# Edge-slot work on GpSimd, one block ahead of a flag, one pair compare, and wider dense sums in a graph layer with an expert layer

### Which function is being tuned?

```python
y = layernorm(x)
msgs = y[src] * edge_weight[:, None]
agg = segment_sum(msgs, dst, 3125)
x = x + agg @ weight                       # graph layer
z = layernorm(x)[None]
# router on the mean of z over the nodes; top 2 of 8 experts
h = gelu(einsum('nd,edf->enf', z, W1) + b1)       # 512 hidden
y = einsum('enf,efd->end', h, W2) + b2
x = x + layernorm(weighted_sum(y) + z) * gamma + beta
```

### Which lines change?

The casts of edge records and the arithmetic of edge slots go from ScalarE and VectorE to GpSimd, and the order of loads and of small work among the y blocks is changed to fit. The seven banks of block 0 (one-hots, products, laying out) are placed ahead of the flag; the flag is set in the midst of them, and gathered chunks are summed from step 7 (counted from 0) instead of 4. `pair_hot` becomes one compare against a combined index, and the edge weight is applied by ScalarE as the scale of its copy into `lo_hot`, one tile at a time. A block's row of the adjacency matrix takes 128 columns instead of 125. In dense blocks one product of 512 columns (high matrix by both parts of y) and one of 256 replace three of 256; their two halves are added by VectorE in `make_x1`.

```diff
-FIRST_CHUNK_SLOT = 4
+FIRST_CHUNK_SLOT = 7
+ADJ_PITCH = 128
...
-            adj = sb1("adj", [P, 2, 2, blocks, BLK], F32R)
+            adj = sb1("adj", [P, 2, 2, blocks, ADJ_PITCH], F32R)
...
 # GpSimd, among its lookups
+            def cast_edges(g):
+                n = groups[g][2]
+                pool.wait_ge(edge_in[g], 16)
+                pool.tensor_copy(e_f[0:n, g, :, :], e_raw[0:n, g, :, 0:2].rearrange("p e f -> p f e")).then_inc(edge_cast, 1)
+            def place_dense(g):
...
+                pool.tensor_scalar(found_t[:, at], d_away[:, at], float((TILE // 2 + 1) ** 2), 1024.0, ALU.is_ge,
+                                   ALU.mult).then_inc(away_set, 1)
...
+                pool.tensor_tensor(d_pair[:, at], d_rel[:, at], found_t[:, at], ALU.add).then_inc(placed, 1)
+            def place_sparse(g):
...
+            def check_sparse():
...
 # ScalarE, set_lo
-                act.copy(lo_hot[:, u % 3, 0:n, :].rearrange("p t l -> p l t"), lo_bf[:, u % 3, :, 0:n]).then_inc(lo_set, 1)
+                for t in range(n):
+                    at = TILES * (u // BANKS) + BANK * (u % BANKS) + t
+                    a = act.activation(lo_hot[:, u % 3, t, :], lo_bf[:, u % 3, :, t], ACT.Copy, scale=d_wgt[:, at:at + 1])
+                a.then_inc(lo_set, 1)
...
 # ScalarE, behind the y blocks
             for u in range(AHEAD):
                 set_lo(u)
+            act.wait_ge(x_turned, blocks)
+            act.wait_ge(n_stat, 2 * len(batches))
+            for s in range(BANKS):
+                lay_bank(s)
+                set_lo(s + AHEAD)
             act.wait_ge(flag_set, 1)
...
 # TensorE, sum_dense
-                    for n, (a, y) in enumerate(((0, 0), (0, 1), (1, 0))):
-                        mm = pe.matmul(ps_d[i % 2][0:BLK, 0:dim], adj[0:BLK, i % 2, a, b, :], y_rows[0:BLK, b, y, :],
-                                       start=(b == 0 and n == 0), stop=(b == blocks - 1 and n == 2))
+                    pe.matmul(ps_d[i % 2][0:BLK, :], adj[0:BLK, i % 2, 0, b, 0:BLK],
+                              y_rows[0:BLK, b, :, :].rearrange("p h d -> p (h d)"), start=(b == 0), stop=False,
+                              skip_group_check=True)
+                    mm = pe.matmul(ps_d[i % 2][0:BLK, 0:dim], adj[0:BLK, i % 2, 1, b, 0:BLK], y_rows[0:BLK, b, 0, :],
+                                   start=False, stop=(b == blocks - 1), skip_group_check=True)
...
 # TensorE, behind the y blocks
+            for s in range(BANKS):
+                map_bank(s)
+                if s == 2:
...
             pe.wait_ge(flag_set, 1)
...
-                for s in range(steps + DRAIN):
+                for s in range(BANKS, steps + DRAIN):
...
 # VectorE, make_hots
-                if m == 0:
-                    own = slice(TILES * i, TILES * i + TILES)
-                    dve.tensor_tensor(rel_hot[:, :, :], blk_row[:, 0:TILE, :],
...
-                dve.tensor_tensor(pair_hot[:, u % 3, 0:n, :, :],
-                                  blk_hot[:, i % 2, :, own].rearrange("p k t -> p t k").unsqueeze(3).to_broadcast(
-                                      [P, n, blocks, TILE]),
...
+                dve.tensor_tensor(pair_hot[:, u % 3, 0:n, :], iota_b[:, :].unsqueeze(1).to_broadcast([P, n, BLK]),
+                                  d_pair[:, at].unsqueeze(2).to_broadcast([P, n, BLK]), ALU.is_equal).then_inc(hot_made, 1)
...
 # VectorE, make_x1
+                if wide:
+                    dve.tensor_tensor(at, at, ps_d[n % 2][0:BLK, dim:2 * dim], ALU.add).then_inc(x1_half, 1)
+                    dve.wait_ge(x1_half, n + 1)
                 dve.tensor_tensor(at, at, sums, ALU.add).then_inc(x1_made, 1)
...
 # VectorE, behind the y blocks
+            for s in range(BANKS):
+                make_hots(s + AHEAD)
+                if s == 0:
+                    count_found()
+                if s in window_at:
+                    dve.wait_ge(win_zero, 1)
+                    dve.wait_ge(placed, 2)
+                    make_window(window_at[s])
+                lay_low(s)
+                if s == BANKS - 2:
+                    set_flag()
```

More of the change, by code:

```diff
@@ L39 @@
 X_FIRST = 2
+ADJ_PITCH = 128
+ZERO_PART = 7
 SPAN_TILES = 3
@@ L165, in gnn_moe @@
             lo_hot = sb1("lo_hot", [P, 3, BANK, BLK])
[L166 to L169, removed]
+            pair_hot = sb1("pair_hot", [P, 3, BANK, BLK])
             win_hot = sb1("win_hot", [P, HALF_WIN, WIN])
@@ L177, in gnn_moe @@
             d_blk = sb1("d_blk", [P, tiles_all], BF16)
-            d_rel = sb1("d_rel", [P, tiles_all], BF16)
+            d_pair = sb1("d_pair", [P, tiles_all], BF16)
             d_raw = sb1("d_raw", [P, 3, tiles_all])
@@ L189, in gnn_moe @@
             found_sum = sb1("found_sum", [P, 1])
-            e_f = sb1("e_f", [P, 2, 2, P])
             iota_i = sb1("iota_i", [P, BLK], I32)
+            iota_b = sb1("iota_b", [P, BLK], BF16)
             lo_row = sb1("lo_row", [P, BLK, BANK], BF16)
-            blk_row = sb1("blk_row", [P, blocks, TILES], BF16)
             side_i = sb1("side_i", [P, 1 + 3 + 6], I32)
@@ L243, in gnn_moe @@
                 e_raw = shared(at, "e_raw", [P, NGR, P, 3], I32)
+                e_f = shared(at, "e_f", [P, NGR, 2, P])
                 seg_i = shared(at, "seg_i", [P, NGR, SEARCH], I32)
@@ L248, in gnn_moe @@
                 tile_f = shared(at, "tile_f", [P, tiles_all])
+                d_rel = shared(at, "d_rel", [P, tiles_all])
+                d_away = shared(at, "d_away", [P, tiles_all])
                 found_t = shared(at, "found_t", [P, tiles_all])
                 found_u = shared(at, "found_u", [P, chunks_all])
-            adj = sb1("adj", [P, 2, 2, blocks, BLK], F32R)
+            adj = sb1("adj", [P, 2, 2, blocks, ADJ_PITCH], F32R)
         zt = sb("zt", [P, blocks, 2, KD, PAD], F32R)
@@ L304, in gnn_moe @@
         rows_set = sem("rows_set")
+        away_set, checked = sem("away_set"), sem("checked")
         floored = sem("floored")
@@ L324, in gnn_moe @@
         x1_in = [sem(f"x1_in{q}") for q in range(spans + 1)]
-        x1_made = sem("x1_made")
+        x1_half, x1_made = sem("x1_half"), sem("x1_made")
         t_stat, t_rooted, t_scaled = sem("t_stat"), sem("t_rooted"), sem("t_scaled")
@@ L381, in _ @@
             load_rows(X_FIRST, 5, x_in[0])
-            sp.wait_ge(x_turned, 1)
             load_rows(5, 10, x_in[1])
-            sp.wait_ge(x_turned, 5)
+            sp.wait_ge(x_turned, 3)
             load_rows(10, 15, x_in[2])
+            sp.wait_ge(x_turned, 8)
+            load_rows(15, 20, x_in[3])
             store_rows(0, 5)
[L387 to L390, removed]
+            sp.wait_ge(x_turned, 13)
             load_rows(20, 25, x_in[4])
             sp.dma_start(b1_rows[:, :], b1.rearrange("e (f p) -> (e f) p", p=P)).then_inc(small_in, 16)
-            for lo, hi in parts[2:]:
+            for lo, hi in parts[1:]:
                 store_rows(lo, hi)
@@ L503, in _ @@
             pool.wait_ge(counted, 7)
-            pool.tensor_copy(lo_row[:, :, :], iota_i[:, :].unsqueeze(2).to_broadcast([P, BLK, BANK]))
-            pool.tensor_copy(blk_row[:, :, :], iota_i[:, 0:blocks].unsqueeze(2).to_broadcast([P, blocks, TILES])
-                             ).then_inc(rows_set, 1)
+            pool.tensor_copy(iota_b[:, :], iota_i[:, :])
+            pool.tensor_copy(lo_row[:, :, :], iota_i[:, :].unsqueeze(2).to_broadcast([P, BLK, BANK])).then_inc(rows_set, 1)
+            zeros = win_wgt[:, :, :, :].rearrange("p j h n -> p j (h n)").bitcast(F32)
+            pool.memset(zeros[:, 0:ZERO_PART, :], 0.0)
             segments = dst.rearrange("(h e) -> h e", e=SEARCH)
@@ L521, in find_edges @@
                     in_offset=bass.IndirectOffsetOnAxis(ap=at_i[0:n, g:g + 1], axis=0)).then_inc(edge_in[g], 16)
+            def cast_edges(g):
[3 more added lines that the diff above has]
+            def place_dense(g):
+                at = slice(groups[g][1], groups[g][1] + groups[g][2])
+                h = [h for h in range(NGR) if groups[h][0] == "dense"].index(g)
+                pool.wait_ge(wgt_kept, g + 1)
+                pool.tensor_tensor(d_rel[:, at], d_raw[:, 1, at], tile_f[:, at], ALU.subtract).then_inc(away_set, 1)
+                pool.wait_ge(away_set, 6 * h + 1)
+                pool.tensor_scalar(d_away[:, at], d_rel[:, at], float(TILE // 2), None, ALU.subtract).then_inc(away_set, 1)
+                pool.wait_ge(away_set, 6 * h + 2)
+                pool.tensor_tensor(d_away[:, at], d_away[:, at], d_away[:, at], ALU.mult).then_inc(away_set, 1)
+                pool.wait_ge(away_set, 6 * h + 3)
+                pool.tensor_scalar(found_t[:, at], d_away[:, at], float((TILE // 2 + 1) ** 2), 1024.0, ALU.is_ge,
+                                   ALU.mult).then_inc(away_set, 1)
+                pool.wait_ge(floored, 3 * h + 3)
+                d_five, d_first = tile_f[:, at], d_away[:, at]
+                pool.tensor_scalar(d_five, d_blk[:, at], float(TILE), None, ALU.mult).then_inc(away_set, 1)
```

(125 more changed lines are left out.)

8 lines of the change are left out of this document (removed).

### What did one profiled run look like?

One profiled execution on the slowest core, in us unless ns is written; L12 is line 12 of the kernel. 1 busy time (PEld: TensorE's weight loads), 2 busy tenths in 40 slices (PEclk: granted clock), 3 DMA queues, 4 the chain that ended last, 5 costly groups with the idle time before them and its releaser, 6 DMA issues.

```text
span 533.5 us, 9961 instructions
## 1 busy us (share of the span) xinstructions
PE 470.3 (88%) x3575; PEld 454.3 (85%) x3575; DVE 434.2 (81%) x1062; ACT 290.1 (54%) x595; POOL 301.6 (57%) x246
## 2 busy tenths in 40 slices
PE   5676598899989999999999999951699999999994
PEld 3564498899989999989999999950699999999993
DVE  7756798798999999989999989425365789988975
ACT  2574664556566756655656656232484554554533
POOL 6620288777788787777777767700502235533432
PEclk9988979999999999999999999995599999999998
DMA  5884565777777777777777686738995011100112
GB/s 145 222 238 150 165 172 156 199 248 211 217 230 219 204 222 219 224 219 231 202 225 223 202 244 196 223 110 232 306 251 128 2 29 30 31 10 20 30 31 67
DMA packets 43988, 89.13 MB, mean 167 GB/s; under 512 B 5828, under 2 KB 27540, under 8 KB 43936
## 3 DMA queue, kind: packets, MB, share of 16 engines
q0 software_dynamic: 15984, 50.40, 32.4%
q1 hardware_dynamic: 27952, 38.07, 25.0%
HBM read 69.19 MB, written 19.25 MB: 166 GB/s over the span
## 4 chain that ended last, share of the span: by engine, by line
PE 60%; DVE 21%; ACT 6%; DMA 5%; issue 5%; POOL 1%; SPq 1%; DVEq 0%; POOLq 0%; ACTq 0%
PE ps_d L874 15%; PE ps_adj L961 9%; PE ps_s L889 8%; PE ps_adj L863 8%; PE ps_d L977 6%; PE ps_s L977 6%; DVE pair_hot L1151 5%; PE ps_t L961 3%; DVE adj L1162 2%; DVE lo_bf L1146 2%; PE ps_adj L826 2%; DMA raw<-table,s_idx 2%; DVE win_wgt L1183 1%; POOL raw L543 1%; DVE n_stats L1058 1%
## 5 line engine op out<-in xcount | busy, mean ns | idle before, releaser
L543 POOL DMA_INDIRECT raw<-table,s_idx x187 | 222.1, 1188 | 95.0 <-issue 78.0
L874 PE MATMUL ps_d<-y_rows,adj 125*125 125x256 f32 x1050 | 147.8, 288 | 3.6 <-DVE adj L1162 3.6
L874 PEld LDWEIGHTS ps_d<-y_rows,adj 125*125 125x125 f32 x1050 | 130.1, 186 | 4.5 <-DVE adj L1162 4.4
L674 ACT CAST lo_hot<-lo_bf 128x500 f32<-128x500 bf16 (+1 forms) x98 | 97.2, 994 | 47.0 <-DVE lo_bf L1146 46.6
L1151 DVE TENSOR_TENSOR pair_hot<-blk_hot,rel_wgt 128x500 f32<-128x500 bf16 (+1 forms) x98 | 106.3, 1084 | 0.0
L863 PE MATMUL ps_adj<-pair_hot,lo_hot 128*125 128x125 f32 x700 | 94.1, 275 | 7.1 <-ACT lo_hot L674 5.9
L863 PEld LDWEIGHTS ps_adj<-pair_hot,lo_hot 128*125 128x125 f32 x700 | 85.9, 191 | 8.9 <-ACT lo_hot L674 7.0
L889 PE MATMUL ps_s<-raw,win_wgt 128*125 128x256 f32 x561 | 86.7, 287 | 3.9 <-DMA raw<-table,s_idx 2.4
L683 ACT CAST adj<-ps_adj 125x500 fp32r<-125x500 f32 (+1 forms) x98 | 57.8, 590 | 46.1 <-PE ps_adj L863 45.8
L889 PEld LDWEIGHTS ps_s<-raw,win_wgt 128*125 128x125 f32 x561 | 75.3, 190 | 5.4 <-issue 3.6
L1353 DVE TENSOR_TENSOR h_l<-h_x,h_h 128x378 fp32r<-128x378 f32 (+1 forms) x72 | 50.5, 703 | 21.0 <-ACT h_x L768 20.2
(11 more groups left out here) (214 smaller groups left out, 650.0 us busy)
## 6 DMA issues: line engine op xcount, KB each, us to landing
z_cols<-z_ring SPq DMA_DIRECT2D x25, 252.0 KB, 4.9
zt<-z_cols SPq DMA_DIRECT2D x8, 756.0 KB, 14.7
table<-y_rows SPq DMA_DIRECT2D x4, 1120.0 KB
x_ring<-in_x_dram SPq DMA_DIRECT2D x25, 125.0 KB
x_rows<-x_ring SPq DMA_DIRECT2D x25, 125.0 KB
raw<-table,s_idx POOLq DMA_INDIRECT x187, 4.5
x_sb<-x_rows SPq DMA_DIRECT2D x8, 336.0 KB
out_dram<-y_out SPq DMA_DIRECT2D x8, 336.0 KB
```

Of the source, the lines that this page charges most:

```text
L543: pool.indirect_dma_start(out=raw[:, c % RING, :, :].rearrange("p h d -> p (h d)").bitcast(F32), out_offset=None, in_=table, in_offset=bas ...
L674: act.copy(lo_hot[:, u % 3, 0:n, :].rearrange("p t l -> p l t"), lo_bf[:, u % 3, :, 0:n]).then_inc(lo_set, 1)
L874: mm = pe.matmul(ps_d[i % 2][0:BLK, 0:dim], adj[0:BLK, i % 2, a, b, :], y_rows[0:BLK, b, y, :], start=(b == 0 and n == 0), stop=(b == bloc ...
```

### How long did it take before?

| | before |
|---|---|
| median of three runs | 536.71 us |
| lowest, highest | 533.3, 537.09 us |
| the profiled execution's own time | 535.36 us |
| span of the profile | 533.5 us |
| TensorE busy (matmuls) | 470.3 us, 88% |
| VectorE busy | 434.2 us, 81% |
| ScalarE busy | 290.1 us, 54% |
| GpSimd busy | 301.6 us, 57% |
| HBM traffic | 166 GB/s over the span |

### What was predicted before the run?

TensorE was taken to bound the edge stage, GpSimd close behind. Fewer products (7 us) and an earlier start (9 us) gave 16 us by TensorE, against 12 by GpSimd; it took 15, so 522 us, range 508 to 533.

### Did it help?

Faster: a run takes 0.88% less time than it did.

Over all runs of the changed kernel the median is 530.16 us (10 runs, 528.69 to 531.28), against 534.77 us for the kernel before (10 runs): ratio 0.9912, 95% interval 0.9894 to 0.9930, so 4 to 6 us faster. The profiled execution took a span of 528.2 us; before, 533.5.

A forecast was written before the change was run, and what follows sets the result against it.

The forecast's parts named there:

- weight loads: Dense products of the edge stage: 350 of 1050 fall away at some 20 ns each, 7 us less on TensorE.
- The second step: Start of the edge stage: first dense sums near 66 instead of 75.38, 9 us earlier, counted in full toward TensorE's 16 us.
- The flag: Ahead of the edge stage: the flag now waits for six banks, so gathers start near 65 us.
- GpSimd's bound: Edge stage: 187 gathers at 1.43 us from 65 end near 333 us, against 345 before, some 12 us earlier.
- VectorE's relief: Edge stage: pair matrix from 1095 to about 650 ns, about 40 us over 98 calls, but VectorE isn't the bound.
- ScalarE's four scaled copies: Edge stage: ScalarE gets four scaled copies for one cast and has slack for them; no time was counted.
- The experts' part: The expert stage behind the edge stage: untouched by the change.

### Why was the prediction right in direction and wrong in size?

The prediction was 522 us with a range of 508 to 533, from an edge stage that would end some 12 to 16 us earlier. The time was 530.2 us: inside the range, but a third of the 15 us foreseen.

**The main cause of the outcome.** The kernel is 5 us faster because the part ahead of the edge stage got shorter: the last part of y is done at 44.4 us instead of 57.8, the dense sums start 8.0 us earlier, and the stage ends 5.4 us earlier. The edge stage itself did not get shorter (277.4 us from the first to the last dense product before, 280.0 us after), because TensorE streams columns in it almost without pause (63.8 us busy of 65 from 135 to 200 us, 63.0 before), and the change takes no columns away. Runs bear out both halves. Re-ordering the edge work in the kernel before, with nothing moved to GpSimd, no block ahead of the flag, the old pair matrix and the narrow products, took 530.8 us, so that it gains as much as the whole change; in the changed kernel itself, the shares of the order and of the work moved to GpSimd were not taken apart. Its dense sums, with every old instruction of the stage, took 276.7 us; those of the changed kernel, with block 0 put back behind the flag and all the new instructions, took 275.5, of which 1.8 us are gathered chunks that the other one sums ahead of them. And adding 256 columns to each of 350 dense products in the changed kernel cost 35.5 us of the 40 that their columns take. Leaving 256 columns out of each saved only 16 of 41 us, so another limit lies close below.

**The step that failed first: weight loads.** For the 350 products that the wide ones save, the prediction took "some 20 ns as tied to the instruction, so 350 x 20 = 7 us" off the stage. It measured 3 ns each, 1 us: a product follows the one before it after 118 ns at 256 columns and after 233 ns at 512. With the three narrow products put back the kernel took 530.8 us against 530.2. The 20 ns came from comparing 141 ns (the dense group's busy time over its count) with 117 ns (all matmuls of the stretch over theirs). That difference wasn't a cost: busy time of a group includes the drain of its last matmul while the next group already runs (twelve products show 1.60 us busy, and the next group starts 1.44 us after them), and the 117 ns holds shorter products of 125 columns. Start-to-start times would have told it.

The Trainium skill, page "TensorE: Matmul & The Clock Gate", section "Back-to-back issue gap", gives N/2.4 + 2.5 ns as the isolated gap at the full clock, 109 ns for 256 columns and 216 for 512; the trace has 118 and 233, 8% above both. The same section's figure of about 131 ns for N = 512 in a stream of loads and products doesn't hold here; the measured 233 ns decides.

**The second step: that all of the earlier start arrives at the end.** The prediction added 9 us of earlier start to the 7 us of weight loads, 16 us in all by TensorE. The start was forecast well: dense sums at 66 (measured 67.1), gathers at 65 (65.84). But only 5.4 of the 8.0 us arrived, because the stage had kept its work and grew by 2.6 us from the first dense product to the last:

- Five chunks that the kernel before summed ahead of its first dense product now come behind it (15 products, 15 x 118 ns = 1.8 us).
- TensorE stands 2.7 us for the first gather, and its granted clock, after it had stood for the count, the flag and the gather, is 0.74 on average from 40 to 80 us, part at 2.4 and part at 1.2 GHz, where it was 0.87. With block 0 put back behind the flag the same products took 275.5 us instead of 280.0, without that wait: 4.5 us came with the block ahead of a late flag. How they divide into wait and clock was not isolated.
- Against these stand 1 us of the wide products and shorter waits: from 80 to 325 us what TensorE waited fell from 9.0 to 6.6 us, and of it the part for VectorE's laying out from 3.6 to 0.5.

Together that is 1.8 + 4.5 - 1.0 - 2.4 = 2.9 us, an estimate from these rows, beside 2.6 measured.

**The flag.** The prediction saw that the flag would wait for six banks, but not for GpSimd: its last edge cast, its slot work and 3.1 us of clearing run in one line from 31.6 to 52.9 us, and VectorE stands 7.7 us for it with the banks of block 0 behind it. With the count two banks later the kernel took 527.3 us, so 3 us of the gain are lost there. With block 0 behind the flag again it took 528.7 us: as it is placed in this change, the block ahead of the flag brings nothing.

**GpSimd's bound.** The stage was to be held by 187 gathers at 1.43 us. A gather took 1.03 us, or 1.22 with its issue time, and GpSimd waited 39.3 us in 195 for TensorE. The bound was loose, and wasn't reached. In the sum it had been set aside anyway: as a limit it allowed 12 us, and the prediction took 15.

**Where it was right.** VectorE's relief was kept out of the sum: its pair matrix fell from 1095 to 622 ns and its busy time from 434.2 to 385.9 us, and the stage did not get shorter. ScalarE's four scaled copies (400 ns each) didn't hold the stage up either: TensorE waited 0.3 us for them from 80 to 325 us. The experts' part stayed: 181.0 and 181.1 us.

### What carries over to other kernels?

Before pricing fewer, larger instructions on a full engine, measure from start to start whether the instruction or its columns cost the time; a group's busy time over its count overstates it. When one engine streams without pause, relief of its neighbours is worth only the waits they caused (here some 2 us), and a gain must come from work taken away from it or from a stage that starts earlier. Work given to an idle engine can become the one line that a flag waits for: follow it to its last consumer, and place that consumer where nothing else stands behind it.

### What did the runs show of the hardware?

- The wide product with its single weight load runs hardly faster per column: 233 ns for 512 columns, 118 for 256, at a granted clock of 1.00.
- GpSimd's issue of a gather took, in the mean from 135 to 330 us, 1191 ns before and 1180 in the re-ordered kernel, both with the old pair matrix on VectorE, and 1023 to 1034 ns in all kernels with the new compare. The Trainium skill, page "GPSIMD Engine Reference", in its section "Specifications", lists GpSimd's SBUF interfaces as shared with VectorE, with contention from instructions that have two SBUF inputs; the old and the new pair matrix both have two, the old one for 1095 ns, the new one for 622. The trace is in line with it, but no run isolated it.
- GpSimd's nine instructions for the slots of one dense group took 4.9 us (32.09 to 36.99), 0.40 to 0.67 us each for 128 x 125 elements, where VectorE had placed them with two of 0.28 us and the one-hots of each block on top. In the changed kernel this work was on the path.
